# Decoder layer on eight cores: one batch's silu and five rounding operations change engines, and all engine orders are written anew

## The diff under test

Batch 0's silu becomes one Silu on ScalarE, and the factor of two goes. The rounding operations (0,0), (0,1), (1,0), (1,1) and (2,0) go to GpSimd; (2,1), (3,0) and (3,1) stay on VectorE. The call lists of all engines and the table of PSUM banks are replaced by new ones; the work in them is otherwise the same. The core of the diff, with a part of the new lists:

```diff
-SILU_VECTOR, SILU_SCALAR = ((0, 0), (0, 1)), ((1, 0), (1, 1), (2, 0), (2, 1), (3, 0), (3, 1))
-
+SILU_SCALAR = tuple((c, i) for c in range(4) for i in range(2))
+
+ROUND_POOL = tuple((c, i) for c in range(4) for i in range(2))[:5]
+ROUND_VECTOR = tuple((c, i) for c in range(4) for i in range(2))[5:]
...
-A_S = ((7, 1, 3, 6), (0, 5, 2, 4), (4, 2, 6, 3), (5, 7, 1, 0))
+A_S = ((1, 6, 7, 3), (4, 2, 0, 5), (3, 7, 2, 1), (5, 6, 0, 3))
...
+        def c_round_hidden(engine, c, i):
+            b = FFN[c][0]
+            engine.wait_ge(c_s2, c + 1)
+            engine.wait_ge(w_q, 2)
+            if c >= BACK:
+                engine.wait_ge(c_qturned, nth(c - BACK, i))
+            engine.tensor_scalar(hr[c][i], act_[c][i], r2[:, b:b + 1], MAGIC, ALU.mult, ALU.add).then_inc(ROUND_DONE[c, i][0], 1)
...
# GpSimd's list
+            c_round_h(0, 0)
+            c_round_h(0, 1)
             c_hidden_dq(0)
             c_hidden_dq(1)
+            c_round_h(1, 0)
+            c_round_h(1, 1)
+            c_round_h(2, 0)
             c_hidden_dq(2)
             c_hidden_dq(3)
...
# ScalarE's list
-            c_tanh_half(0, 0)
             b_raws(3)
             c_centre(1, 0)
             c_centre(1, 1)
             b_outT(3)
-            c_tanh_half(0, 1)
+            c_silu(0, 0)
             c_inputs(2)
+            c_silu(0, 1)
+            ternary_shift(1)
+            c_centre(2, 0)
             c_silu(1, 0)
...
-            def c_silu(c, i):
-
-                dve.wait_ge(c_tanh, SILU_DONE[c, i][1])
-                dve.scalar_tensor_tensor(act_[c][i], act_[c][i], 1.0, bank[C_TH[c][i]][:, :], ALU.add, ALU.mult).then_inc(c_act, 1)
...
# TensorE's list
             a_project_v(0)
-            a_project_v(1, (a_prod, 6))
-            b_project_v(0, (a_v, 1))
-            turn_mask()
-            b_project_k(0)
-            a_project_q(3, 0, (a_prod, 8))
-            a_project_q(3, 1, (a_v, 2))
-            a_scores(0, (b_k, 2), (a_prod, 10))
-            b_project_k(1)
-            b_project_v(1)
-            a_turn_max(0)
-            a_scores(1, (b_k, 4), (a_nmax, 1))
+            a_project_q(3, 0, (a_prod, 6))
+            a_project_v(1)
+            a_project_q(3, 1)
+            b_project_k(0, (a_prod, 8))
+            a_scores(0, (a_v, 2), (a_prod, 10))
+            b_project_k(1)
+            b_project_v(0, (a_prod, 12))
+            b_project_v(1, (b_k, 2))
+            turn_mask()
+            a_turn_max(0, (b_k, 4))
+            a_scores(1, (m_copied, 1), (a_nmax, 1))
```

More of the change, by code:

```diff
@@ L41 @@
 ROT_VECTOR, ROT_POOL = ((0, 0), (0, 1), (2, 0), (2, 1)), ((1, 0), (1, 1), (3, 0), (3, 1), (4, 0), (4, 1), (5, 0), (5, 1))
-SILU_VECTOR, SILU_SCALAR = ((0, 0), (0, 1)), ((1, 0), (1, 1), (2, 0), (2, 1), (3, 0), (3, 1))
+SILU_SCALAR = tuple((c, i) for c in range(4) for i in range(2))
+ROUND_POOL = tuple((c, i) for c in range(4) for i in range(2))[:5]
+ROUND_VECTOR = tuple((c, i) for c in range(4) for i in range(2))[5:]
 MASK_PE = 4
[L47 to L51, removed]
-A_S = ((7, 1, 3, 6), (0, 5, 2, 4), (4, 2, 6, 3), (5, 7, 1, 0))
[L53 to L73, removed]
+K_PROJ = (0, 4)
+Q_PROJ = ((7, 1), (3, 2), (5, 7), (2, 0))
+A_V = (6, 3)
+TABLES_T = 3
+MASK_T = 0
+A_S = ((1, 6, 7, 3), (4, 2, 0, 5), (3, 7, 2, 1), (5, 6, 0, 3))
+A_MAXT = (5, 7, 0, 2)
+A_W = ((6, 4), (0, 4), (5, 0), (7, 2))
+A_SUM = (3, 6, 4, 2)
+A_SPR = ((1, 7), (6, 4), (4, 2), (2, 1))
+A_WO = (5, 7, 1, 3)
+A_X1T = (4, 5, 6, 5)
+B_K = (4, 5)
+B_V = (2, 4)
+B_Q = (7, 2, 6, 5)
+B_S = ((3, 6, 4, 0), (2, 5, 1, 7), (4, 0, 3, 6), (7, 1, 2, 5))
+B_MAXT = (7, 0, 5, 4)
+B_W = (0, 1, 0, 5)
+B_RT = (4, 1, 4, 2)
+B_OT = (2, 1, 4, 3)
+B_WO = (2, 1, 0, 1)
+C_X = (4, 1, 6, 2)
+C_UP = ((6, 3), (7, 0), (4, 0), (1, 2))
+C_TH = ((4, 7), (1, 5), (3, 0), (1, 2))
+C_TQ = ((3, 4), (3, 7), (0, 4), (7, 5))
+C_DOWN = (5, 6, 4, 5)
+W_TOTAL = 1
 def count(per_batch, b, j):
@@ L216, in decoder_layer @@
                 "amax", "clip", "s1", "round", "dq1", "xr", "xturned", "xh", "xl", "up", "mid", "left", "right", "tanh",
-                "act", "sact", "lprod", "lsum", "hturned", "amax2", "clip1", "clip2", "s2", "dq2", "rounded", "qturned", "hq", "down",
+                "act", "sact", "lprod", "lsum", "hturned", "amax2", "clip1", "clip2", "s2", "dq2", "rounded", "prounded", "qturned", "hq", "down",
                 "res", "st", "mv", "ve", "rstd", "nb", "out"))
@@ L534, in _ @@
             spread_tables()
-            head_picks()
+            a_sum(1, 0)
+            a_sum(1, 1)
             b_context_high(0)
@@ L546, in _ @@
             a_xbias(0)
+            a_sum(5, 0)
+            a_sum(5, 1)
             a_xbias(1)
             a_xbias(2)
-            a_sum(5, 0)
-            a_sum(5, 1)
             a_out_low(0, 0)
@@ L582, in _ @@
             c_round_x(1)
+            x1_bias(2)
             c_dequant_x(1)
+            x1_bias(3)
             b_rsd(2)
             b_layernorm(2)
+            c_round_x(2)
             c_token_dq(2)
-            c_round_x(2)
             c_dequant_x(2)
@@ L735, in c_activate @@
                 if c >= BACK:
-                    act.wait_ge(c_rounded, nth(c - BACK, i))
+                    act.wait_ge(*ROUND_DONE[c - BACK, i])
                 act.activation(act_[c][i], bank[C_TH[c][i]][:, :], function, scale=scale).then_inc(done, 1)
-            def c_tanh_half(c, i):
-                c_activate(c, i, ACT.Tanh, 0.5, c_tanh)
             def c_silu(c, i):
@@ L771, in _ @@
             weights_high(2)
+            copy_tables()
             weights_high(3)
@@ L785, in _ @@
             b_keys(1, 1)
+            copy_mask()
             out_weights_high()
@@ L817, in _ @@
             a_out_high(2, 0)
-            ternary_round(0)
+            a_out_high(2, 1)
             a_spreads(3, 0)
             a_spreads(3, 1)
-            a_out_high(2, 1)
-            ternary_shift(0)
+            ternary_round(0)
+            a_out_high(3, 0)
+            a_out_high(3, 1)
             a_x1s(1)
-            a_out_high(3, 0)
             b_queries(1)
+            ternary_round(1)
             b_exps(0, 0)
@@ L843, in _ @@
             b_queries(3)
+            ternary_shift(0)
             b_exps(2, 0)
@@ L873, in _ @@
             c_silu(2, 0)
[L874 removed]
+            c_silu(2, 1)
             c_quantised(0, 1)
@@ L1162, in _ @@
             weights_low(2)
+            a_rope(0)
             weights_low(3)
@@ L1167, in _ @@
             weights_low(5)
-            a_rope(0)
+            a_vsum(0, 0)
+            a_vsum(0, 1)
             a_rope(1)
@@ L1184, in _ @@
             a_col_max(0, 3)
+            b_values(0)
             b_values(1)
@@ L1225, in _ @@
             b_mask_scores(0, 1)
+            b_col_max(0, 0)
+            a_divide(3, 0)
             b_mask_scores(0, 2)
-            b_col_max(0, 0)
+            a_divide(3, 1)
             b_col_max(0, 1)
@@ L1246, in _ @@
             b_col_max(1, 3)
-            a_residual(3)
             b_negative(1)
             b_own_blocks(1)
+            b_inverse(0)
+            b_divide(0)
+            a_residual(3)
             a_stats(3)
@@ L1255, in _ @@
             b_mask_scores(2, 3)
-            b_inverse(0)
             b_col_max(2, 0)
-            b_divide(0)
+            b_residual(0)
+            b_stats(0)
+            b_moments(0)
+            b_inverse(1)
+            b_divide(1)
             b_col_max(2, 1)
@@ L1284, in _ @@
             c_token_max(1)
+            c_token_clip(1)
+            b_negative(3)
+            b_own_blocks(3)
             b_inverse(2)
-            b_negative(3)
             b_divide(2)
-            b_own_blocks(3)
-            c_token_clip(1)
+            c_token_scale(1)
             c_left_tap(0, 0)
-            c_token_scale(1)
-            c_right_tap(0, 0)
+            c_left_tap(0, 1)
             b_residual(2)
-            c_left_tap(0, 1)
             b_stats(2)
@@ L1324, in _ @@
             c_left_tap(2, 0)
+            c_hidden_max(1, 0)
+            c_hidden_max(1, 1)
+            c_hidden_first(1)
+            c_inputs_low(3)
+            c_right_tap(2, 0)
             c_left_tap(2, 1)
-            c_inputs_low(3)
-            c_hidden_max(1, 1)
-            c_right_tap(2, 0)
             c_hidden_clip(1)
-            c_round_h(0, 0)
+            c_right_tap(2, 1)
             c_hidden_scale(1)
[L1332 to L1335, removed]
             c_left_tap(3, 0)
@@ L1705, in _ @@
             a_weigh(0, 1, (a_exp, 5))
-            a_weigh(1, 0)
-            a_scores(2, (a_exp, 8))
-            a_sums(1, (a_spr, 2))
-            a_project_out(0, 0, (a_o, 2))
+            a_scores(2, (a_spr, 2))
+            a_sums(1, (a_o, 1))
+            a_project_out(0, 0)
             a_project_out(0, 1)
-            a_turn_max(2, (a_inv, 2))
-            a_spread_inverse(1, (a_res, 1))
-            a_weigh(1, 1, (a_nmax, 3))
+            a_turn_max(2)
+            a_spread_inverse(1)
+            a_weigh(1, 0, (a_nmax, 3))
             a_shift(2)
-            a_scores(3, (a_o, 4))
```

(72 more changed lines are left out.)

133 lines of the change are left out of this document (53 added, 80 removed).

## The computation

```python
x = _layernorm(x + self_attention(x))             # 16 heads of 64, 4 key/value heads, rotary
x = _layernorm(x + cross_attention(x, ctx, mask)) # 16 heads of 16
x = _layernorm(x + ffn(x))

def act_quant(x):
    scale = 127.0 / jnp.clip(jnp.max(jnp.abs(x), axis=-1, keepdims=True), 1e-05)
    return jnp.clip(jnp.round(x * scale), -128, 127) / scale

def ffn(x):
    h = bit_linear(x, w1)                 # activations by act_quant, weights ternary; 256 -> 1024
    h = depthwise_conv1d(h, conv_w, conv_b)   # three taps along the sequence
    h = jax.nn.silu(h)
    return bit_linear(h, w2)              # 1024 -> 256
```

## Where the time went without the edit

| | before |
|---|---|
| timed runs | 150.85 and 293.77 us (median 222.31) |
| profiled execution | 149.95 us |
| span of its slowest core (cores 146.0 to 148.2) | 148.2 us |
| TensorE busy | 120.1 us, 81% |
| VectorE busy | 116.6 us, 79% |
| ScalarE busy | 84.5 us, 57% |
| GpSimd busy | 63.0 us, 43% |

### Profiler output for the unedited kernel

How to read it: one execution, slowest core, us unless ns; L and a number is a source line. 1 busy time by engine, 2 the same in 40 slices (tenths; PEclk the granted TensorE clock), 3 DMA queues, 4 the chain that set the end, 5 groups by cost and what they waited for, 6 DMA issues and landing times. The chain is left out here.

```text
span 148.2 us, 3506 instructions; the slowest of 8 cores (146.0 to 148.2 us)
## 1 busy us (share of the span) xinstructions
PE 120.1 (81%) x1302; PEld 85.9 (58%) x1302; DVE 116.6 (79%) x285; ACT 84.5 (57%) x159; POOL 63.0 (43%) x101
## 2 busy tenths in 40 slices
PE   5958999999769989999997986895799563777850
PEld 5847888665324464665764764673648352876630
DVE  1349999876479586582898788979999998999980
ACT  3357201513587926529783775436777759887462
POOL 8140870497000416907643706757135345100182
PEclk9999988888999999999999999999999999689999
DMA  3897898898400000000000000000000000000013
GB/s 104 179 269 201 205 108 204 239 318 257 127 0 0 4 0 2 4 0 4 2 0 4 0 0 7 0 0 4 0 0 4 0 0 4 4 0 0 0 35 106
DMA packets 11328, 8.88 MB, mean 60 GB/s; under 512 B 1328, under 2 KB 11056, under 8 KB 11312
## 3 DMA queue, kind: packets, MB, share of 16 engines
q1 hardware_dynamic: 10624, 8.28, 20.9%
q10 hardware_dynamic: 688, 0.39, 1.1%
HBM read 8.14 MB, written 0.52 MB: 59 GB/s over the span
## 5 line engine op out<-in xcount | busy, mean ns | idle before, releaser
L1086 DVE SCALAR_TENSOR_TENSOR stage<-bank,conv_sb,stage 128x127 f32<-128x127 f32 x64 | 17.5, 342 | 0.5 <-ACT stage L729 0.5
L529 POOL TENSOR_TENSOR oT_l<-o,oT_h 128x512 f16<-128x512 f32 x8 | 9.2, 1159 | 18.5 <-ACT oT_h L610 18.5
L959 DVE TRANSPOSE_TENSOR_REDUCE tmax<-bank 128x16 f32<-128x512 f32 x16 | 10.0, 684 | 5.7 <-PE bank L1458 3.5
L729 ACT ACTIVATE stage<-bank,conv_sb 128x128 f32<-128x128 f32 x32 | 11.7, 464 | 3.5 <-issue 2.3
L1378 PE MATMUL bank<-xt_h,w_h 128*128 128x256 f16 x40 | 11.6, 289 | 2.6 <-DVE w_l L909 1.4
L445 POOL TENSOR_TENSOR ve<-mv,eps_ln 128x1 f32<-128x1 f32 x12 | 3.1, 262 | 23.4 <-DVE mv L998 14.2
L1378 PE MATMUL bank<-xt_l,w_h 128*128 128x256 f16 x40 | 11.6, 289 | 0.0
L1378 PE MATMUL bank<-xt_h,w_l 128*128 128x256 f16 x40 | 11.6, 289 | 0.0
L1378 PE MATMUL bank<-w_l,w1q 128*128 128x128 f16 x128 | 9.1, 235 | 3.0 <-DVE w_l L1079 1.5
L668 ACT ACTIVATE probT<-bank 128x512 f32<-128x512 f32 x16 | 8.3, 598 | 5.2 <-PE bank L1475 5.2
L1012 DVE TENSOR_TENSOR bank<-bank,maskT 128x512 f32<-128x512 f32 x16 | 10.0, 690 | 1.6 <-PE bank L1578 1.6
(11 more groups left out here) (169 smaller groups left out, 338.6 us busy)
## 6 DMA issues: line engine op xcount, KB each, us to landing
stage<-in_w_t SPq DMA_DIRECT2D x2, 1024.0 KB, 10.5
stage<-in_w_qkv SPq DMA_DIRECT2D x8, 128.0 KB, 6.3
prob2T<-in_w_o SPq DMA_DIRECT2D x1, 1024.0 KB, 16.4
stage<-in_w_qkv SPq DMA_DIRECT2D x2, 256.0 KB, 4.3
ct_in<-in_ctx_t SPq DMA_DIRECT2D x2, 256.0 KB, 6.1
x_in<-in_x SPq DMA_DIRECT2D x1, 512.0 KB, 13.9
out<-x_in SPq DMA_DIRECT2D x4, 128.0 KB, 1.7
xt_in<-in_x_t ACTq DMA_DIRECT2D x2, 128.0 KB, 4.9
```

Of the source, the lines that this page charges most:

```text
L529: pool.tensor_tensor(oT_l[:, b % 2, 4 * p:4 * (p + 1), :].rearrange("p c s -> p (c s)"), o[:, b % 2, 4 * p * S:4 * (p + 1) * S], oT_h[:, b ...
L729: last = act.activation(y[c][:, k].rearrange("p r s -> p (r s)"), bank[C_UP[c][i]][:, m * n:(m + 1) * n], ACT.Identity, scale=conv_sb[:, k ...
L959: dve.tensor_reduce(tmax[:, b % 2, g, 0:16], bank[A_S[b][g]][:, :].rearrange("p (n s) -> p n s", s=32), AX.X, ALU.max, apply_transpose=Tru ...
L1086: last = dve.scalar_tensor_tensor(y[c][:, k, :, dst], src[:, m, :, frm], conv_sb[:, k, tap:tap + 1], y[c][:, k, :, dst], ALU.mult, ALU.add)
```

## Forecast, written ahead of the run

The prediction took VectorE to bound the kernel from about 105 to 135 us; 3.4 - 0.4 - 0.5 = 2.5 us off a start of 150.4 us gave 147.9 us, with a range from 145.3 to 151.5 us.

## Measured

Faster: a run takes 1.8% less time than it did.

In eleven runs the kernel after took 147.0 to 149.7 us, median 148.0 us; the kernel before, now with ten runs, has a median of 151.1 us. The ratio is 0.982, with a 95% interval of 0.979 to 0.986, so 1.8% or 2.7 us. The profiled execution of the kernel after took 148.0 us, with spans of 143.6 to 146.2 us.

A forecast was written before the change was run, and what follows sets the result against it.

The forecast's parts named there:

- 3.4 us leave a full VectorE.: Feed-forward, VectorE: two silu products (1.3 us) and five roundings (2.1 us) leave, 3.4 us, nearly all in the saturated stretch.
- Some of the freed time turns into waits for TensorE and ScalarE, say 0.5 us.: VectorE's saturated stretch, about 105 to 135 us: 0.5 us of the freed time is lost to waits.
- The rounding for batch 2 makes the tail 0.4 us longer.: Tail: batch 2's rounding, estimated at 0.9 us on GpSimd against 0.48 us on VectorE, is exposed and adds 0.4 us.
- The new orders of the first 100 us count as zero.: First 100 us: the new orders bring zero, as TensorE is busy nearly throughout and its work stays the same.
- Silu on ScalarE costs it nothing.: ScalarE, batch 0: Silu replaces Tanh, the same operation by shape, still with one table load of 1.28 us.
- The way to the other side: Attention stages: new engine orders make an in-order engine wait; 6 us lost would give 153.9 us; slower by over 2%: 0.13.

The follow-up runs named there:

- the first comparison: The kernel after, eleven runs with median 148.0 us, against the kernel before, ten runs with median 151.1 us: ratio 0.982.

## Afterwards

### Why the prediction was right in its number, and where it missed

The prediction was 147.9 us and 148.0 us was measured. It is right in its total, and partly by luck: it set out from 150.4 us where more runs gave 151.1 us, it had 2.5 us off against 2.7 measured, and its steps missed in opposite directions.

**The main cause.** The kernel is 1.8% or 2.7 us faster mainly because VectorE was relieved in the feed-forward and the feed-forward's lists were reordered together. From batch 3's second layer norm to ScalarE's last operation the trace is 1.7 us shorter on every core (24.63 to 22.92 us, medians). The moved silu product and roundings are worth 1.8% inside the new lists (1.013 without them and 0.995 with them, relative to the kernel before, in one comparison). The same moves put into the old lists made the kernel 0.6% slower, and all the new lists without the moves 1.3% slower. Neither half was a gain by itself.

- *"3.4 us leave a full VectorE."* Right in mechanism and, inside the new lists, nearly in size: putting both back cost 3.0 us from batch 3's second layer norm to the last rounding on the cores at full clock; put back singly, the silu products cost 1.2 us there and the roundings 1.7 us. It was right to take 0.42 us for a rounding in a row.
- *"Some of the freed time turns into waits for TensorE and ScalarE, say 0.5 us."* This is the first step that failed. The feed-forward gave 1.7 us, not 2.5. The size had no count behind it. With the old lists all of the 3.4 us turned into waits: TensorE's up-projection of batch 3 waits 2.4 us for an operation that VectorE's list holds behind taps that wait themselves, and TensorE's clock fell in the feed-forward on all eight cores; the runs do not part the two. The new feed-forward order with the same moves took 2.0 us off that stretch (19.16 to 17.20 us, with the old attention lists). The new lists cost 1.3 us of their own, seen with the work unmoved (20.04 against 18.73 us), and 3.0 - 1.3 = 1.7 us.
- *"The rounding for batch 2 makes the tail 0.4 us longer."* Wrong in sign. GpSimd needs 0.69 us, not the estimated 0.9, against 0.48 us on VectorE, but the work beside it goes on. With the roundings on VectorE in the new lists the stretch from the last tap to the last rounding took 4.43 us, and 4.03 us with them on GpSimd, so 0.4 us less; in the old lists the move changed nothing (5.03 and 5.08 us). The other 0.6 us from 5.03 us is the new VectorE list's, which takes one of batch 2's maxima ahead of the last tap. The Trainium skill, "GPSIMD Engine Reference", section 3.1, gives a ratio of 1.96 for an addition of two tensors of 2048 columns; for this operation with one tensor the trace has 0.69 to 0.48, a ratio of 1.4.
- *"The new orders of the first 100 us count as zero."* This step failed too. In the first pair of traces batch 3's second layer norm came 0.8 us earlier by the medians over the cores, and that made up for the 0.8 us missing in the feed-forward; on the slowest core of each trace it was 0.2 us. It does not belong to the change everywhere: in a later comparison, where the kernel before took 148.0 and not 151.1 us, the kernel after came out at 0.995 of it (interval 0.991 to 0.998), and with the old attention lists at 0.988 (0.985 to 0.991). There the new attention orders cost about 1.0 us. A likely reason, which no run isolated: they run GpSimd's two-input operations beside VectorE's, and VectorE's two additions and two small products take 4.3 us where they took 1.6 us with GpSimd idle. The kernel after had the same long operations in the first comparison, so whether they cost anything depends on what else limits that stretch. The reason given, that TensorE is busy nearly throughout and its work stays, missed that from 20 to 30 us VectorE is full as well and either of the two can be the limit, by the granted clock.
- *"Silu on ScalarE costs it nothing."* Right: ScalarE's busy time is 84.5 us in both, with one table load of 1.28 us in the feed-forward in both.
- *The way to the other side,* new orders that make an engine wait some microseconds in the attention stages, named the right kind of risk at six times its size: 1.0 us in the later comparison, none in the first.

The sums come near the measured times. First comparison: 1.7 us from the feed-forward and 0.8 us ahead of it are 2.5 us of the 2.7 between the timed runs; on the slowest cores of the two traces 1.7 and 0.2 are 1.9 us, and the two profiled executions differ by 1.95. The later one: with the old attention lists the stretch from the layer norm to the last rounding is 1.5 us shorter than in the kernel before, and 1.2% or 1.8 us was measured; the new attention orders take about 1.0 us of that away again, which leaves the 0.5% or 0.8 us of the kernel after.

Open: whether the lower clock from 20 to 40 us is what makes the new attention orders pay in the first comparison, and how much of the failure of the moves in the old lists is TensorE's lower clock. The 1.3 us of the new feed-forward lists alone holds for one placement of the roundings, and beside the new attention lists only; others weren't run.

### What to carry to other kernels

Here work taken off a full engine was worth something only where the orders of its neighbours let that engine use the time. Look for an operation in its list that stands behind waiting ones and that another engine needs, and move it up together with the work. Read the gain stretch by stretch between landmarks that both kernels have: a stretch that agrees on all eight cores to hundredths of a us can be read from one trace, while one that spreads by 2 us needs timed runs, on more than one chip. A step priced at zero for lack of a count is a term of the sum like the others, and it can have either sign.

### What the runs showed of the hardware

- VectorE and GpSimd held each other up where both read their operands from SBUF. An addition of two 128x512 tensors on VectorE took 0.64 us with GpSimd idle, and 1.65 and 1.01 us where it started during a GpSimd subtraction of the same size; it then ended 0.56 and 0.54 us after that subtraction. A product of 128x2 took 0.17 us and, beside GpSimd's additions, 0.8 us. GpSimd's subtraction took 1.16 us where it started first, and 2.01 us where it started during VectorE's subtraction of 128x1024. The Trainium skill, "SBUF — State Buffer", section "SBUF: two separate sides", says that the port pair which the two share is an exclusive lock, taken by whichever instruction starts first. The starts and ends above agree with it. The five roundings moved to GpSimd show none of this, 0.68 to 0.69 us each beside VectorE's taps from PSUM.
- Whether a lower granted clock of TensorE in the feed-forward costs anything depends on the order. In the kernel before, core 0 had a mean of 0.66 from 120 to 125 us and core 3 had 1.00, and from batch 3's second layer norm to the last rounding they took 18.75 and 18.72 us, since VectorE was the limit. How busy TensorE was in the 5 us before does not tell the two apart: 2.69 us on core 0, 2.20 us on core 3. In the new lists with batch 0's silu product back on VectorE the same stretch took 19.65 us on a core with 0.66 from 125 to 130 us and 18.22 us on one at 1.00. With the moved work in the old lists all eight cores fell (0.50, which is 1.2 GHz, on core 5 from 120 to 125 us, after 5 us in which TensorE was busy for 3.07). In the kernel after no core falls between 115 and 135 us.
- From 20 to 30 us all eight cores had a mean clock of 0.81 or 0.82 in the first comparison, in both kernels, which is neither of the two levels; matmuls of 256 columns then follow each other at 0.13 us, against 0.11 us just before. In a later comparison the kernel after ran the same matmuls at 1.00 on all eight cores; with the moved work in the old lists, on another chip, cores 0 and 1 had 0.81 and cores 2 and 3 had 1.00. The Trainium skill, "TensorE: Matmul & The Clock Gate", section "Seeing it yourself", tells of a current limiter that takes a die to 13/16 of the clock once three of its cores run dense matmuls. The 0.81 agrees with 13/16. But all eight cores ran these matmuls in the later comparison too, at full clock, so by these runs the limiter does not act in every such stretch, and cores 0 to 3, one die, did not all show it in the same 10 us.
- The comparison matters at the size of the effect: the same kernel before had medians of 151.1, 149.5, 148.3 and 148.0 us in four comparisons, and the same change was worth 1.8% in one and 0.5% in another.
